# One-hots of destinations made on ScalarE instead of VectorE in a graph attention

**Profiler page.** How to read it: one execution, slowest core, us unless ns; L and a number is a source line. 1 busy time by engine, 2 the same in 40 slices (tenths; PEclk the granted TensorE clock), 3 DMA queues, 4 the chain that set the end, 5 groups by cost and what they waited for, 6 DMA issues and landing times. The chain is left out here.

```text
span 2102.5 us, 37018 instructions
## 1 busy us (share of the span) xinstructions
PE 1602.6 (76%) x9101; PEld 1165.2 (55%) x9102; DVE 1318.9 (63%) x2759; ACT 659.0 (31%) x1613; POOL 746.7 (36%) x786
## 2 busy tenths in 40 slices
PE   4499999699880299991096788888888886309998
PEld 3366777466570166661085455555555554309887
DVE  8797666322262022224476888999899994885943
ACT  4555555400041122220021232333223333446332
POOL 7200000030005411115402777777777770573000
PEclk9699999899865599996598799999999998756999
DMA  5345321165711211212424777777777763000001
GB/s 150 37 157 193 125 112 69 47 233 189 269 60 61 80 65 62 65 62 70 139 76 143 224 221 208 210 219 210 205 211 217 212 191 113 0 1 33 0 0 61
DMA packets 117345, 262.89 MB, mean 125 GB/s; under 512 B 23998, under 2 KB 67251, under 8 KB 116795
## 3 DMA queue, kind: packets, MB, share of 16 engines
q0 software_dynamic: 41856, 133.37, 22.1%
q1 hardware_dynamic: 66703, 119.38, 16.9%
q10 hardware_dynamic: 8652, 8.43, 1.3%
HBM read 198.02 MB, written 63.49 MB: 124 GB/s over the span
## 5 line engine op out<-in xcount | busy, mean ns | idle before, releaser
L1866 PE MATMUL a_pm<-a_msg,a_oh 128*128 128x264 f32 x832 | 282.9, 454 | 0.1
L1809 POOL DMA_INDIRECT early<-kv_d,src_i x198 | 222.3, 1123 | 167.9 <-POOLq L1733 107.8
L1936 ACT ACTIVATE a_total<-a_pm x416 | 162.4, 390 | 358.7 <-PE a_pm L1866 318.8
L1843 PE MATMUL a_pq<-a_Q,a_oht 128*128 x1248 | 202.3, 296 | 43.6 <-DVE a_oht L2006 23.7
L1843 PEld LDWEIGHTS a_pq<-a_Q,a_oht 128*128 128x128 bf16 x1248 | 124.3, 101 | 132.9 <-issue 100.8
L311 PE MATMUL b_pc<-G,X 128*128 128x384 bf16 x925 | 196.4, 326 | 0.0
L582 ACT ACTIVATE X<-b_pb 128x400 bf16<-128x400 f32 x296 | 148.6, 504 | 116.0 <-PE b_pb L922 115.6
L754 DVE TENSOR_TENSOR early<-iota_k,slot_key 128x1600 bf16<-128x1600 bf16 x148 | 146.6, 990 | 54.7 <-PE b_pb L922 54.5
L922 PE MATMUL b_pb<-early,oh_b 128*128 128x200 bf16 x1184 | 155.8, 253 | 16.3 <-DVE early L754 11.2
L1809 POOL DMA_INDIRECT X<-kv_d,src_i x130 | 145.2, 1117 | 39.6 <-issue 39.0
L1866 PEld LDWEIGHTS a_pm<-a_msg,a_oh 128*128 128x128 f32 x832 | 133.4, 202 | 31.2 <-issue 5.8
(11 more groups left out here) (402 smaller groups left out, 3147.3 us busy)
## 6 DMA issues: line engine op xcount, KB each, us to landing
cg_d<-X SPq DMA_DIRECT2D x33, 800.0 KB, 3.3
c_ring<-cg_d SPq DMA_DIRECT2D x33, 800.0 KB, 4.4
a_dlrow<-dlr_d SPq DMA_DIRECT2D x26, 512.0 KB
m_w<-in_L_ffn_W SPq DMA_DIRECT2D x16, 512.0 KB, 9.8
zs_d<-zero SPq DMA_DIRECT2D x7, 1024.0 KB, 6.4
m_zin<-zs_d SPq DMA_DIRECT2D x56, 128.0 KB, 2.1
y_d<-m_y POOLq DMA_DIRECT2D x56, 128.0 KB, 2.0
kv_d<-a_kv SPq DMA_DIRECT2D x26, 260.0 KB, 2.0
```

Of the source, the lines that this page charges most:

```text
L1809: pool.indirect_dma_start(kvr[g % KV // 2][:, g % 2, :], None, kv_d[:, :], bass.IndirectOffsetOnAxis(ap=src_i[:, g:g + 1], axis=0))\
L1843: done = nc.tensor.matmul(pq[p % PQ][:, k, :], oht[:, i % 2, 2 * j + k, :], q_rows[:, m * D:][:, bass.ds(where[k], D)], start=(k == 0 and ...
L1866: nc.tensor.matmul(pm[:, bass.ds(banks["at"][k % 8], VW)], oh[:, k, :], msg[:, s % MSGS, :], start=False, stop=False, skip_group_check=Tru ...
L1936: nc.scalar.activation(total[:, bass.ds(banks["to"][k % 8], VW)], pm[:, bass.ds(banks["of"][k % 8], VW)], ACT.Copy).then_inc(taken, 1)
```

**Starting point.**

- time, median of 3 runs: 2105.16 us (2103.08 to 2109.51)
- profiled execution: 2104.1 us, span 2102.5 us
- busy in the span: PE, VectorE, ScalarE, GpSimd: 76%, 63%, 31%, 36%
- busy from 1400 to 1500 us, within the attention: PE, VectorE, ScalarE, GpSimd: 86.0, 90.4, 30.6, 79.3 us of 100
- granted TensorE clock, 1400 to 1500 us: 0.95
- gathers of the attention, first and last start: 1138.1 and 1727.3 us

**Reference program.**

```python
edge_index = jnp.stack([src, dst])
x = x + _L0_gnn_ref(_layernorm(x), ..., edge_index)        # two graph convolutions
x = x + _L0_ffn_ref(_layernorm(x)[None], ...)[0]           # mixture of experts
x = x + _L1_gnn_ref(_layernorm(x), edge_index, ...)        # attention over the edges
x = x + _L1_ffn_ref(_layernorm(x)[None], ...)[0]           # top-k FFN
...
logits = jnp.einsum('ehd,ehd->eh', q[dst], k[src]) / jnp.sqrt(jnp.float32(D))
seg_max = jax.ops.segment_max(logits, dst, num_segments=n)
expv = jnp.exp(logits - seg_max[dst])
denom = jax.ops.segment_sum(expv, dst, num_segments=n)
attn = expv / denom[dst]
agg = jax.ops.segment_sum(attn[:, :, None] * v[src], dst, num_segments=n)
```

**Modification.** The one-hots of destinations are no longer compared on VectorE, half a step (8 slots, 1,024 columns) at a time. ScalarE makes them in two stages: for each slot an activation with |destination - lane| (`apart`), and for each half step one with relu(1 - that) (`one_hots`). They stand between the copies of sums in ScalarE's list. The one-hots have three places of half a step instead of two; the third lies in the room of `x_flat`, and the places for gathered rows are 36 instead of 38.

```diff
--- before.py
+++ after.py
@@ -1665,7 +1665,7 @@
         BANK = 512
         MSGS = 8
         PQ = 3
-        KV = 38
+        KV = 36
 
         LATE = KC + 1 + KC * FH + FC * D + FC + 3 * D
         late = keep("late", [P, LATE])
@@ -1748,11 +1748,12 @@
                 carves = [carver(early, EARLY), carver(late, LATE), carver(x_flat, BLOCKS * D)]
                 kvr = []
                 for room, size in zip(carves, (EARLY, LATE, BLOCKS * D)):
-                    kvr += [room([P, 2, RW]) for g in range(size // (2 * RW))]
+                    kvr += [room([P, 2, RW]) for g in range(min(size // (2 * RW), KV // 2 - len(kvr)))]
                 kvr = kvr[:KV // 2]
                 assert len(kvr) == KV // 2 and KV % 2 == 0 and MSGS % 2 == 0
                 carve = carves[1]
-                oh = sb("a_oh", [P, U, P])
+                oh_rooms = sb("a_oh", [P, 2, U // 2, P])
+                oh = [oh_rooms[:, 0, :, :], oh_rooms[:, 1, :, :], carves[2]([P, U // 2, P])]
                 oht = sb("a_oht", [P, 2, U, P], BF16)
                 dlrow = sb("a_dlrow", [P, U, P], BF16)
                 qk = sb("a_qk", [P, 2, 2, D])
@@ -1788,12 +1789,12 @@
                 brk_in = [sem(f"a_brk_in{half}") for half in range(2)]
                 (row_in, oht_set, q_set, multiplied, reduced, lt_turned, lt_set, scanned, spread, ends_set, ends_in,
                  cross_chain, cross_set, starts_in, start_chain, mt_set, mt_turned, grown_set, factor_set, at_first_set,
-                 factors, grow_set, corrected, less_set, weight_set, oh_ready, msg_set, product, taken,
+                 factors, grow_set, corrected, less_set, weight_set, apart_set, oh_ready, msg_set, product, taken,
                  cleared, blank_set) = (sem(f"a_{n}") for n in (
                      "row_in", "oht_set", "q_set", "multiplied", "reduced", "lt_turned", "lt_set", "scanned", "spread",
                      "ends_set", "ends_in", "cross_chain", "cross_set", "starts_in", "start_chain", "mt_set", "mt_turned",
                      "grown_set", "factor_set", "at_first_set", "factors", "grow_set", "corrected", "less_set",
-                     "weight_set", "oh_ready", "msg_set", "product", "taken", "cleared", "blank_set"))
+                     "weight_set", "apart_set", "oh_ready", "msg_set", "product", "taken", "cleared", "blank_set"))
                 block = ph.enter_context(nc.Block())
                 reason = "a slot's block is below BLOCKS"
 
@@ -1863,7 +1864,7 @@
                             pe.wait_ge(msg_set, s // 2 + 1)
                             nc.tensor.matmul(pm[:, VW:][:, bass.ds(banks["ahead"][k % 8], 4)], identb[:, :], none[:, 0:4], start=True,
                                              stop=False, skip_group_check=True)
-                            nc.tensor.matmul(pm[:, bass.ds(banks["at"][k % 8], VW)], oh[:, k, :], msg[:, s % MSGS, :], start=False,
+                            nc.tensor.matmul(pm[:, bass.ds(banks["at"][k % 8], VW)], oh[s // (U // 2) % 3][:, k % (U // 2), :], msg[:, s % MSGS, :], start=False,
                                              stop=False, skip_group_check=True).then_inc(product, 1)
 
                     pe.wait_ge(cleared, 9)
@@ -1936,6 +1937,21 @@
                             nc.scalar.activation(total[:, bass.ds(banks["to"][k % 8], VW)],
                                                  pm[:, bass.ds(banks["of"][k % 8], VW)], ACT.Copy).then_inc(taken, 1)
 
+                    def apart(h, lo, hi):
+                        if not 0 <= h < 2 * STEPS:
+                            return
+                        wait_count(act, product, U // 2 * (h - 2))
+                        for k in range(lo, hi):
+                            nc.scalar.activation(oh[h % 3][:, k, :], lane[:, :], ACT.Abs, scale=-1.0,
+                                                 bias=dl[:, U // 2 * h + k:U // 2 * h + k + 1]).then_inc(apart_set, 1)
+
+                    def one_hots(h):
+                        if not 0 <= h < 2 * STEPS:
+                            return
+                        act.wait_ge(apart_set, U // 2 * (h + 1))
+                        part = oh[h % 3][:, :, :]
+                        nc.scalar.activation(part, part, ACT.Relu, scale=-1.0, bias=ones[:, 0:1]).then_inc(oh_ready, 1)
+
                     act.wait_ge(blank_set, 1)
                     act.wait_ge(cleared, 9)
                     for i in range(STEPS + 2):
@@ -1948,31 +1964,46 @@
                             for n, at in enumerate((0, P - 1)):
                                 nc.scalar.activation(ends[:, n, :], of_slot[:, :], ACT.Copy, scale=MT[:, at:at + 1])\
                                     .then_inc(ends_set, 1)
-                        take(e, 9, 11)
+                        take(e, 9, 10)
+                        apart(2 * c + 1, 0, 2)
+                        take(e, 10, 11)
+                        apart(2 * c + 1, 2, 4)
                         take(e, 11, 12)
                         if on:
                             act.wait_ge(grown_set, c + 1)
                             wait_count(act, at_first_set, c)
                             nc.scalar.activation(factor[:, :], grown[:, :], ACT.Exp, scale=SCALE).then_inc(factor_set, 1)
                         take(e, 12, 13)
+                        apart(2 * c + 1, 4, 6)
                         if on:
                             act.wait_ge(factors, c + 1)
                             wait_count(act, corrected, c)
                             nc.scalar.activation(grow[:, :], p_grow, ACT.Copy).then_inc(grow_set, 1)
                         take(e, 13, 14)
-                        take(e, 14, 16)
+                        apart(2 * c + 1, 6, 8)
+                        take(e, 14, 15)
+                        one_hots(2 * c + 1)
+                        take(e, 15, 16)
                         if on:
                             act.wait_ge(less_set, c + 1)
                             wait_count(act, msg_set, PR * c)
                             nc.scalar.activation(wx[:, :, :], less[:, :, :], ACT.Exp, scale=SCALE).then_inc(weight_set, 1)
+                        apart(2 * i, 0, 2)
+                        if on:
                             take(c, 0, 2)
+                        apart(2 * i, 2, 4)
+                        if on:
                             take(c, 2, 4)
                         if i < STEPS:
                             act.wait_ge(lt_turned, i + 1)
                             wait_count(act, scanned, i)
                             nc.scalar.activation(LT[:, :], pl, ACT.Copy).then_inc(lt_set, 1)
+                        apart(2 * i, 4, 6)
                         if on:
                             take(c, 4, 6)
+                        apart(2 * i, 6, 8)
+                        one_hots(2 * i)
+                        if on:
                             take(c, 6, 8)
 
                 @block.vector
@@ -2005,13 +2036,6 @@
                         wait_count(dve, q_set, PR * (i - 1))
                         nc.vector.tensor_scalar(oht[:, i % 2, :, :], dlrow[:, :, :], number[:, 0:1], None, ALU.is_equal)\
                             .then_inc(oht_set, 1)
-
-                    def one_hots(c, half):
-                        wait_count(dve, product, U * (c - 1) + U // 2 * (half + 1))
-                        at = slice(U // 2 * half, U // 2 * (half + 1))
-                        nc.vector.tensor_tensor(oh[:, at, :], lane[:, :].unsqueeze(1).broadcast_to([P, U // 2, P]),
-                                                dl[:, U * c + U // 2 * half:U * c + U // 2 * (half + 1)].unsqueeze(2)
-                                                .broadcast_to([P, U // 2, P]), ALU.is_equal).then_inc(oh_ready, 1)
 
                     def message(c, lo, hi):
                         if not 0 <= c < STEPS:
@@ -2087,8 +2111,6 @@
                                 .then_inc(start_chain, 1)
                         multiply(i, 4)
                         if on:
-                            one_hots(c, 0)
-                        if on:
                             dve.wait_ge(start_chain, 3 * c + 3)
                             nc.vector.tensor_tensor_scan(MT[:, ::-1], brk[:, half, P:0:-1], MT[:, ::-1], starts[:, 1:2], ALU.add,
                                                          ALU.max).then_inc(mt_set, 1)
@@ -2118,8 +2140,6 @@
                         message(c, 4, 6)
                         reduce(i, 7)
                         message(c, 6, 8)
-                        if on:
-                            one_hots(c, 1)
 
                     nc.vector.memset(none[:, :], 0.0).then_inc(cleared, 1)
                     nc.vector.memset(share8[:, :], 1.0 / HEADS).then_inc(cleared, 1)
```

**Forecast.** It took the step to be set by a loop through VectorE, TensorE and ScalarE: -1.13 + 1.4 = +0.3 us a step, +8 us over 26 steps, less some 2 us in the last steps, giving 2111.5 us, range 2080 to 2130.

**Outcome.** The kernel now needs 1.3% more time.

The changed kernel is slower: 2131.54 us median of four runs (2131.25 to 2141.19), against 2106.65 us before (2103.08 to 2109.51); the ratio is 1.013, 95% interval 1.0097 to 1.0163. The forecast was 2111.5 us with a range of 2080 to 2130. The profiled execution of the changed kernel is the longest of the four, 2141.19 us; the other three lie within 0.4 us of 2131.5.

A forecast was written before the change was run, and what follows sets the result against it.

The forecast's parts named there:

- the direction: Whole kernel: slower was given a chance of 0.44, faster 0.33, within 0.3% 0.23.
- 1.4 us a step: Cross scan: ScalarE's added activations between the copy of LT and the ends make it come about 1.4 us later.
- The two places fewer: Places for gathered rows: should cost nothing, GpSimd having waited only 1.5 us for places.
- the term of -1.13 us for the middle one-hot: VectorE, mid-step: removing this one-hot from the loop frees about 1.13 us, of which TensorE may not let all through.
- the prediction's +0.3: Attention step: net change of -1.13 + 1.4 = +0.3 us, over 26 steps +8 us.
- the one-hot at the end of a step: VectorE, ahead of the wait for LT: removing this 1.2 us only makes that wait longer.
- The stated way to the other side: Faster case: TensorE's register loads and fetches hide ScalarE's new work, 1.13 us kept in 24 steps, 2078 us; faster 0.33.
- The small prices: ScalarE's added activations: about 0.28 us for each of 16 small ones, some 1.0 us for each of two large.

**Why the prediction was right or wrong.**

**Main cause.** ScalarE works through its list in order, and two short pieces of that list lie on the loop that sets the step: its copy of LT (the logits turned, which VectorE's first scan reads) and its ends (the values at the first and last edge of each slot, from which TensorE and then VectorE's cross scan carry the maxima across slots). The change put four small activations and a large one (2.5 us) between the two. The takes behind them, the copies of finished sums, came late, so TensorE's next sums and the matmul of the ends, so VectorE's cross scan, whose wait grew from 9.9 to 49.7 us in 26 steps. With that block alone moved behind the ends, the work unchanged, the kernel took 2077.59 us instead of 2131.54: 2.6% less, and 1.5% less than before the change.

**Right: the direction (slower, at a chance of 0.44), and where the loss arises.** The prediction put the cost on the ends and the cross scan and gave 1.4 us a step for it; the stretch from the first scan to the cross scan grew by 1.52 us (4.77 to 6.29). The two places fewer were held to cost nothing, and with 36 places alone the ratio was 0.9995.

**Wrong: the term of -1.13 us for the middle one-hot, taken as kept.** The sum was -1.13 + 1.4 = +0.3 us a step; measured are +1.01. The prediction had said that TensorE might not let all of the 1.13 us through, and its sum took them whole all the same. Behind the cross scan the changed kernel won back only 0.37 us: the stretch from the cross scan to the correction (VectorE's multiplication of the running sums) went from 9.65 to 9.89 us, the one from there to the next first scan from 8.37 to 7.76. With the block moved behind the ends, these two stretches won back 1.25 us (to 9.40 and 7.37). The 0.88 us between go with TensorE's granted clock, which the prediction had left as it was: from 1200 to 1650 us it was 0.92 in the changed kernel and 0.98 with the block moved. Stretches from cross scan to correction that take 9.3 us at a granted clock of 1.00 took 11.3 us at 0.71 and 13.8 us at 0.55. So of the 2.33 us a step that the block's place costs, about 1.50 are the wait itself and 0.49 + 0.39 lie in the two stretches behind it. At the clock that the kernel had with the block moved, the changed step would be 1.52 - 1.25 = +0.27 us longer, an estimate that meets the prediction's +0.3.

Why the clock fell is open. In the steps shown TensorE waited 1.21 us for the late take where it had waited 0.69, and 0.49 us for the ends where it had not waited. In the stretch of 11.3 us the matmuls slow down right behind two such waits (1.21 and 0.23 us): a pair of sums takes 1.24 us there and 0.71 us ahead of them. But such waits alone do not do it. With ScalarE's work added and VectorE's one-hots kept, the cross scan waited as long, TensorE made about as many matmuls in the same 450 us and stood idle for 76 of them (64 in the changed kernel, 69 before), and the granted clock was 0.95, as before the change. The lowest clock came only where the late takes and the shorter list of VectorE met, and no run tells how. The Trainium skill, "TensorE: Matmul & The Clock Gate", Part 1, says that activity releases the throttle of the array. The rows show the two speeds within a step: before the change, six fetches took 0.92 us at a granted clock of 1.00 (2.4 GHz) and 1.49 us at 0.50 (1.2 GHz). That less activity brought the changed kernel's clock down they do not show.

**Wrong in size and in kind: what the removal is worth.** With VectorE's one-hots left out and nothing added, the kernel gained 1.9%, 1.26 us a step, above the 1.13 us that the prediction allowed at most. The middle one-hot's own stretch shortened by just 0.34 us, since TensorE then held the correction back (21.7 us of waits in 26 steps, 4.7 before). The rest came from a wait that the prediction had not looked at: TensorE had waited 0.91 us a step for the turned one-hots, and then waited for them in three steps only. The prediction gave nothing for the one-hot at the end of a step; since both were left out together, how much each of the two gives was not tried.

**The stated way to the other side was there.** The prediction's faster case, 2078 us if ScalarE's new work is hidden, is what the kernel gave with the block behind the ends (2077.59 us). It came by the order of ScalarE's list, not by TensorE's register loads hiding the work, as the prediction had put it. That the numbers agree is luck: 24 times 1.13 us were to be gained, and the gain measured was 1.32 us a step, most of it not where the middle one-hot stood.

**The small prices** were low too: 0.39 us for a small activation and 1.14 us for a large one, not 0.28 and 1.0, so the block is 2.5 us and not 2.3. That hardly moved the outcome: the wait was put at 1.4 us and is 1.52. The profiled execution of the changed kernel also has a long tail: from its last first scan to its last sum are 30.3 us against 22.3 before (at a granted clock of 0.66 and 0.92). It is 10 us longer than the kernel's other runs; that the tail makes this difference is likely, but they left no trace.

**What to carry to other kernels.**

An engine that is busy a third of the time has room in sum, not everywhere in its list: find the pair of instructions there that lie on the loop (here a copy and the ends, 3.5 us apart), and put new work behind the second, where the engine waits for others anyway. Where a new wait on TensorE's path costs more than its length, read the granted clock in the stretches behind it: here 0.88 us a step lay there, though the same wait beside a fuller VectorE left the clock alone. And run the removal and the addition separately before judging a move of work. Here the removal alone gave -1.9% and the addition alone +1.7%; the change, which is both, gave +1.3% and not their sum, and with one block moved in a list it gave -1.5%.

**What was not expected of the hardware.**

GpSimd's gathers became shorter when VectorE made no one-hots: in the page's groups the gathers into one of the rooms took 1123 ns on average before and 1034 ns in the changed kernel, and 1025 ns with the one-hots left out and nothing added, so it is their going that counts. The places do not: with 36 of them alone the mean was 1118 ns. The shortest are 0.94 us in all of them; the longest were 2.33 us before and 1.56 us after. In the kernel before, all 36 gathers longer than 1.5 us ran at the same time as a one-hot; the 61 gathers that overlapped one took 1.73 us on average, the other 355 took 1.01. One that started beside a one-hot of 1.22 us took 2.01 us instead of 0.95:

```profile
1691.93 1.22 DVE L2012 TENSOR_TENSOR a_oh<-lane,dl 128x1024 f32<-128x1024 f32 x1
...
1691.96 2.01 POOL L1809 DMA_INDIRECT early<-kv_d,src_i  x1 [0.30 <-issue]
```

ScalarE's one-hots, of the same size and type, leave the gathers alone: 1028 ns with all of ScalarE's work at other places. VectorE's multiplications waited only 11 to 15 us in all for gathered rows, in each of these kernels, so nothing in the runs shows that the shorter gathers moved the time by themselves.
